# Attention block with LoRA FFN on one core: batch 2's statistics and batch 1's sums with e issued earlier on VectorE and ScalarE

**Trace summary.** The page is one execution under the profiler, slowest core; times in us unless marked ns, Lnnn a source line. Parts: engine busy times, 40 slices in busy tenths (PEclk is TensorE's granted clock), DMA queues, the critical chain, the costliest instruction groups (busy, mean ns, idle before and its releaser), DMA issues.

```text
span 519.7 us, 8246 instructions
## 1 busy us (share of the span) xinstructions
PE 507.3 (98%) x3016; PEld 451.7 (87%) x3016; DVE 364.6 (70%) x825; ACT 276.6 (53%) x588; POOL 377.6 (73%) x228
## 2 busy tenths in 40 slices
PE   7999999968999999999999999999999999999997
PEld 7789888957989899898988989898898989889897
DVE  5768776946668765795848858687666848476594
ACT  3668467255482657547472674816565461735450
POOL 4768927199949968799669987699697976671730
PEclk9999999979999999999999999999999999999999
DMA  8020014000050100501032010501003010100102
GB/s 253 25 81 3 1 48 156 1 40 1 1 203 1 42 0 9 196 1 42 1 104 100 1 41 1 202 2 42 0 1 121 2 41 1 42 0 2 42 0 82
DMA packets 7681, 25.08 MB, mean 48 GB/s; under 512 B 836, under 2 KB 2778, under 8 KB 6746
## 3 DMA queue, kind: packets, MB, share of 16 engines
q1 hardware_dynamic: 7498, 24.54, 13.0%
q10 hardware_dynamic: 144, 0.03, 0.0%
HBM read 16.17 MB, written 8.39 MB: 47 GB/s over the span
## 4 chain that ended last, share of the span: by engine, by line
PE 87%; POOL 6%; DVE 3%; ACT 2%; DMA 1%; issue 1%; POOLq 0%; DVEq 0%
PE o_ps L1200 11%; PE o_ps L1199 10%; PE o_ps L1198 10%; PE g_ps L1070 9%; PE g_ps L1071 9%; PE g_ps L1072 9%; PE s_ps L1070 8%; PE s_ps L1072 8%; PE s_ps L1071 8%; POOL p_lo L532 2%; POOL x_t L518 2%; ACT s L693 1%; POOL xt_lo L524 1%; DMA small<-in_small 1%; PE o_ps L1070 1%
## 5 line engine op out<-in xcount | busy, mean ns | idle before, releaser
L532 POOL TENSOR_TENSOR p_lo<-s,p_hi 128x1024 fp32r<-128x1024 f32 x60 | 143.8, 2429 | 32.2 <-ACT p_hi L700 32.1
L693 ACT ACTIVATE s<-s,e 128x512 f32<-128x512 f32 x128 | 84.1, 713 | 119.0 <-DVE s L922 119.0
L1198 PE MATMUL o_ps<-v_hi,p_hi 128*128 128x258 f32 x480 | 134.9, 281 | 2.1 <-POOL p_lo L532 2.1
L1200 PE MATMUL o_ps<-v_lo,p_hi 128*128 128x256 f32 x480 | 136.1, 283 | 0.0
L1199 PE MATMUL o_ps<-v_hi,p_lo 128*128 128x258 f32 x480 | 135.2, 282 | 0.0
L1198 PEld LDWEIGHTS o_ps<-v_hi,p_hi 128*128 128x128 f32 x480 | 91.3, 190 | 4.2 <-POOL p_lo L532 2.5
L1199 PEld LDWEIGHTS o_ps<-v_hi,p_lo 128*128 128x128 f32 x480 | 91.1, 190 | 1.6
L1200 PEld LDWEIGHTS o_ps<-v_lo,p_hi 128*128 128x128 f32 x480 | 90.2, 188 | 0.0
L881 DVE SCALAR_TENSOR_TENSOR tile_max<-s_ps,e,tile_max 128x512 f32<-128x512 f32 x80 | 59.9, 749 | 35.1 <-PE s_ps L1072 33.4
L1070 PE MATMUL s_ps<-xt_hi,zt_hi 128*128 128x512 f32 x192 | 75.1, 391 | 0.3 <-ACT raw L684 0.3
L1071 PE MATMUL s_ps<-xt_lo,zt_hi 128*128 128x512 f32 x192 | 74.8, 389 | 0.0
(11 more groups left out here) (167 smaller groups left out, 1004.1 us busy)
## 6 DMA issues: line engine op xcount, KB each, us to landing
out<-base SPq DMA_DIRECT2D x15, 512.0 KB, 2.7
x_sb<-in_L_attn_x SPq DMA_DIRECT2D x7, 1024.0 KB, 8.2
x_t<-in_x_t SPq DMA_DIRECT2D x6, 1024.0 KB, 6.2
x_sb<-in_L_attn_x SPq DMA_DIRECT2D x4, 256.0 KB, 5.2
out<-base SPq DMA_DIRECT2D x4, 128.0 KB, 1.9
s<-in_L_attn_wk SPq DMA_DIRECT2D x1, 256.0 KB, 4.5
s<-in_L_attn_wq SPq DMA_DIRECT2D x1, 256.0 KB, 5.0
s<-in_L_attn_wv SPq DMA_DIRECT2D x1, 256.0 KB, 5.2
```

The costliest lines, as they stand in the source:

```text
L532: nc.gpsimd.tensor_tensor(p_pair(g, p_lo_sb, j), s_pair(j), p_pair(g, p_hi_sb, j).bitcast(f32), ALU.subtract).then_inc(p_lo_made, 1)
L693: nc.scalar.activation(s[:, n, :], s[:, n, :], ACT.Exp, bias=e[b % 2][:, n:n + 1]).then_inc(p_made, 1)
L1198: nc.tensor.matmul(o[:, 0:D + ONES], hi, v_hi[i][:, n, 0:D + ONES], start=first, stop=False)
L1200: mm = nc.tensor.matmul(o[:, 0:D], hi, v_lo[i][:, n, :], start=False, stop=last)
```

**Starting point.**

- median of 3 runs: 523.61 us (521.95 to 523.65)
- profiled execution: own time, span: 521.79 us, 519.7 us
- mean granted TensorE clock: 0.993
- busy PE, DVE, ACT, POOL: 507.3 (98%), 364.6 (70%), 276.6 (53%), 377.6 (73%) us
- PEclk by 40th of the span: 9 everywhere but 7 in the ninth slice (104 to 117 us)
- chain that ended last: PE 87%, POOL 6%, DVE 3%, ACT 2%

**Computes.**

```python
xn = layernorm(x)                                  # no gain, no bias
q, k, v = xn @ wq.T + bq, xn @ wk.T + bk, xn @ wv.T + bv
attn = softmax(q @ k.T / 16)
ffn = xn @ W.T + b + xn @ (up_aux @ (lora_up @ (lora_down @ down_aux))).T
out = x + attn @ v + ffn
```

**Patch.** Batch 2's bn_stats go from the end of chunk g = 0 into single places between the tile maxima of g = 0 and g = 1 on VectorE. Its `make_mean_var` stands ahead of the last tile maximum of g = 1, its `make_rstd` ahead of the last `add_first_ffn` on GpSimd, twelve of its sixteen `make_stat_cols` ahead of the loop on ScalarE and the other four inside g = 0, and its `make_stat_row` at the end of g = 0 instead of g = 1. `make_e_sum(1)` and `make_e(1)` on ScalarE stand ahead of the loop. At the head, VectorE makes `xn` of tile 3 ahead of `vf_lo`, GpSimd holds its first products until both of VectorE's first `xn` are made, and two banks of `first_z` are swapped with the waits that go with them. `make_raw(1, 1)` stands one exp earlier, and `shift_raw(1)` ahead of `make_x_bias(1)`.

```diff
-        FIRST_Z_BANKS = (s_ps[0], s_ps[1], o_ps[0], o_ps[1])
+        FIRST_Z_BANKS = (s_ps[0], s_ps[1], o_ps[1], o_ps[0])
@@ gpsimd
             pool.wait_ge(e_row_made, 1)
+            pool.wait_ge(first_xn_made, 2)
             make_first_prod(0, 0)
...
             make_p_lo(0)
+            make_rstd(2)
             add_first_ffn(PAIRS - 1)
             pool.wait_ge(first_ffn_added, PAIRS)
+            shift_raw(1)
             make_x_bias(1)
-            shift_raw(1)
-            make_rstd(2)
             make_p_lo(1)
@@ scalar
-            def make_stat_cols(b):
+            def make_stat_cols(b, quads=range(QUADS)):
...
-                for r in range(QUADS):
+                for r in quads:
...
             make_p(0, 6)
+            make_raw(1, 1)
             make_p(0, 7)
             make_p_hi(0, 3)
-            make_raw(1, 1)
+            make_e_sum(1, range(TILES))
+            make_e(1)
+            make_stat_cols(2, range(QUADS - 1))
 
             for g in range(LAST):
...
-                if c == (0 if b else 1) and b + 2 < B:
+                if b > 0 and c == 0 and b + 2 < B:
                     make_stat_cols(b + 2)
...
                 make_p(g + 1, 4)
+                if g == 0:
+                    make_stat_cols(2, range(QUADS - 1, QUADS))
                 make_groups_hi(b, c, 2)
...
-                if c == 0 and b + 1 < B:
+                if c == 0 and 0 < b < B - 1:
                     make_e_sum(b + 1, range(TILES))
                     make_e(b + 1)
@@ vector
+            make_first_xn(3)
             dve.wait_ge(wv_hi_made, 1)
             nc.vector.tensor_tensor(vf_lo[:, :, 0:D], wv_t_sb, vf_hi[:, :, 0:D].bitcast(f32), ALU.subtract)\
               .then_inc(wv_lo_made, 1)
-            make_first_xn(3)
             turned_lo(0)
...
             for n in range(2, TILES):
                 make_tile_max(0, n)
+                if n == 5:
+                    dve.wait_ge(x_loaded[0], DMA)
+                if n in (5, 6):
+                    make_stats(2, range(n - 5, n - 4))
...
             for i in range(HELD):
                 shift(0, i)
+            make_stats(2, range(2, 5))
             first_v_lo(3)
...
                 for n in range(2, TILES):
                     make_tile_max(g + 1, n)
+                    if g == 0 and n in (4, 5, 6):
+                        make_stats(2, range(n + 1, n + 2))
+                    if g == 0 and n == 6:
+                        make_mean_var(2)
...
-                if g == 1:
-                    make_stat_row(2, 0)
-                    make_stat_row(2, 1)
...
                 if g == 0:
                     nc.vector.tensor_reduce(e_row_sum[:, :], e_row, AXIS, ALU.add).then_inc(e_row_sum_made, 1)
-                    dve.wait_ge(x_loaded[0], DMA)
-                    make_stats(2, range(TILES))
-                    make_mean_var(2)
+                    make_stat_row(2, 0)
+                    make_stat_row(2, 1)
@@ tensor, first_z
                 if k == 2:
+                    pe.wait_ge(ffn_summed, 1)
+                elif k == 3:
                     pe.wait_ge(first_v_lo_made, 3)
-                elif k == 3:
-                    pe.wait_ge(ffn_summed, 1)
```

**After the run.** The edit saved 2.2% of the run time.

The changed kernel takes 510.97 us (median of 4 runs, 510.75 to 511.43); the kernel before, run beside it, 522.78 us (521.94 to 523.65). The ratio is 0.9775, with a 95% interval of 0.9752 to 0.9798: faster by about 11.8 us, where 9.1 us were forecast. The profiled executions differ by 10.8 us of span (519.7 and 508.9 us).

What follows compares the result with a forecast made beforehand. TensorE was taken to bound the kernel nearly everywhere; 3.9 (stop) + 2.6 (slow clock) + 2.1 (p_lo wait) + 0.5 (head) = 9.1 us off 523.6 gave 514.5 us, range 511.5 to 518.5.

Steps and rivals of the forecast that it cites:

- this chain: Chunk g = 1: late rows of batch 2's statistics delay GpSimd's normalization, then ScalarE, VectorE and TensorE; GpSimd idles 11.8 us.
- the term for the head: Ahead of the loop: turning the second pair of tiles starts up to 0.8 us sooner; half counted, 0.5 us off.
- the base: Whole kernel before the change: 523.6 us, from which the forecast gains were subtracted.
- the stop: Late in chunk g = 1: TensorE waits 3.9 us for VectorE's base; predicted to vanish.
- slow clock: TensorE from near 109.3 to 114.6 us: 5.3 us at half speed lose 2.6 us; predicted to vanish.
- the wait for p_lo: After the g = 1 gap: TensorE waits 2.1 us for GpSimd's p_lo; predicted to vanish.
- The strongest way to the other side: Before g = 1's exponentials: ScalarE overrun, 4 us stop, 3 us half-clock, p_lo wait kept; 523 us; same 0.05, slower 0.02.
- the few tenths: Moved work on VectorE and ScalarE: fits idle places nearly exactly; a few tenths of delay there have slack.
- an earlier p_lo(1): GpSimd: with the sums with e no longer ahead of p_hi(1), p_lo(1) starts and ends some 3 us earlier.

**Why the prediction was right in its mechanism and wrong in its size.**

**The main cause.** The change is faster because VectorE makes the rows of batch 2's statistics at 72 us instead of 101.5 us, before GpSimd needs them. With these two transposes alone put back, the changed kernel took 520.81 instead of 510.97 us, and TensorE stopped for 3.9 us and waited 2.7 us for p_lo again. The prediction named this chain (rows, normalization on GpSimd, xt_hi and v_hi on ScalarE, base on VectorE, TensorE), and in the trace after, no wait of TensorE for it is left.

**The steps that failed: the size of the term for the head, and the base.** The forecast of 514.5 us was 3.5 us too long. Of that the base makes 1.8 us (below), the head 0.9 us, and the stop with its slow clock and the wait for p_lo 0.7 us. For the head (the swaps ahead of the loop) the prediction counted 0.5 us, about half of what it saw at the turn of the second pair of tiles, in the belief that loads would take the rest. With the changes at the head alone the span fell by 1.4 us (1.8 us counted from VectorE's first xn, which started 0.4 us later in that execution), and without them the changed kernel took 512.73 us instead of 510.97. The changed kernel's trace places 1.4 us: it is 0.7 us ahead behind the turn, 0.4 more behind the swapped banks of first_z, 0.3 more behind raw(1, 1). Nothing of it was waited for later. The last two were not counted at all. At the turn, the xn of tile 3 on VectorE met a product on GpSimd, in the trace before and then after:

```profile
9.10 1.71 POOL L479 TENSOR_TENSOR prod<-x_t,e_row 128x512 f32<-128x512 f32 x1
...
9.61 1.35 DVE L816 TENSOR_SCALAR x_t<-x_sb,norm_stats,shift_rstd 128x256 f32<-128x256 f32 x1
```

```profile
9.22 0.41 DVE L823 TENSOR_SCALAR x_t<-x_sb,norm_stats,shift_rstd 128x256 f32<-128x256 f32 x1 [0.60 <-POOL shift_rstd L461]
...
9.77 2.85 POOL L479 TENSOR_TENSOR prod<-x_t,e_row 128x512 f32<-128x512 f32 x2 [0.58 <-DVE x_t L823]
```

Beside GpSimd's product the same xn took VectorE 1.35 us, ahead of it 0.41; the new wait on GpSimd keeps the two apart. It is so in all seven traces: 1.35 or 1.36 us in the old order, 0.41 in the new. No run has the new order without the new wait, so how the 0.7 us divide between the two is not shown. The Trainium skill, in "SBUF — State Buffer", section "SBUF: two separate sides", says that VectorE (in some of its operations) and GpSimd lock one pair of ports against each other for a whole instruction; this trace agrees, with 0.41 against 1.35 us.

**The terms of the stop.** The prediction added 3.9 us of stop, 2.6 of slow clock and 2.1 of waiting for p_lo, 8.6 us in all. With batch 2's statistics and the sums with e moved, and the head left as it was, the span fell by 9.0 us, or 9.3 counted from VectorE's first xn. The sum is near, but its middle term is not a term of its own: in the kernel before, from the arrival of the rows at 101.5 us until the end of p_lo(2) at 130.1 GpSimd works without a break (the lines from 106.47 on; none has a wait), and that chain decides when TensorE goes on with the sums.

```profile
99.15 2.36 DVE L866 STREAM_TRANSPOSE prod<-stat_cols 128x1024 f32<-128x1024 f32 x2
...
106.47 2.35 POOL L540 TENSOR_TENSOR s<-raw,tile_max 128x1024 f32<-128x1024 f32 x1
108.78 4.82 POOL L518 TENSOR_TENSOR x_t<-x_t,prod 128x1024 f32<-128x1024 f32 x2
113.56 2.41 POOL L524 TENSOR_TENSOR xt_lo<-x_t,xt_hi 128x1024 fp32r<-128x1024 f32 x1
...
118.21 2.43 POOL L524 TENSOR_TENSOR xt_lo<-x_t,xt_hi 128x1024 fp32r<-128x1024 f32 x1
120.56 9.56 POOL L532 TENSOR_TENSOR p_lo<-s,p_hi 128x1024 fp32r<-128x1024 f32 x4
```

When TensorE was kept busy through the stop, so that its clock stayed at 1.00, the kernel before took 523.68 against 523.44 us, as the 2.6 us came back in a longer wait for p_lo and in a slow clock behind it. Runs of one kernel, that with the rows put back, agree with this: one had a mean granted clock of 0.997 and took 520.66 us, and three with 0.993 took 520.20 to 520.38. Taking away the slow clock alone was worth nothing; taking away the cause of the delay was worth all three. They came to 9.3 us instead of 8.6: 6.7 for stop and slow clock, by how far the same instructions moved ahead, and 2.6 for the wait.

**The base.** This is the larger of the two missed sizes. The sum was read from an execution of 521.8 us and taken off a median of 523.6 us, without a reason for the difference. The kernel before scatters from 521.7 to 524.8 us, in two groups near 522.0 and 523.5 us; the waits were read in one of the lower. The changed kernel's four runs (510.75 to 511.43) show no such groups, so the change takes this difference away too; its cause is not shown. These 1.8 us, and the 1.7 us by which the spans fell more than forecast (10.8 against 9.1), are the whole distance from 514.5 to 511.0 us. Either the head or the base at its measured size would have brought the forecast to 513.6 or 512.7 us.

**The strongest way to the other side** was that the moved work overran ScalarE's gap and made a new stop. It overran the gap, by more than the few tenths that the prediction allowed: ScalarE ended the first twelve copies at 61.7 us, and its first exponential of the next chunk came 1.7 us behind the start of VectorE's shift (60.02 and 61.69) where it was 0.7 us before (61.46 and 62.18). These 1.0 us more had slack, and no wait of TensorE is listed there. But the danger was near. With the sums with e put back behind the first chunk, VectorE stood 7.75 us at the rows, TensorE stopped 5.0 us, and the kernel took 518.58 us. The prediction saw in the early sums only an earlier p_lo(1); their real service is to free the memory that the rows are written into.

**What to carry to other kernels.**

Before adding up stop, slow clock and later wait of one engine, follow the engine that releases the last of these waits: if it works without a break from the first to the last, they are one delay, and only its start is worth moving. When a producer is moved forward, look for what else must be done with its memory first, and move that too. A sum read from one profiled execution is to be taken off the time of that execution, not off a median of another group.

**What the runs showed of the hardware that was not expected.**

The cost of a slow clock depends on what waits behind it. Where nothing did (the sums put back), 4.6 us at 0.50 cost about 2.3 us in full; where GpSimd's chain ended later anyway, none.

Two traces with the same stop of 3.9 us (the head alone; the rows put back) had a granted clock of 0.50, the lower level of 1.2 GHz, for about 7 us in one, from within the stop, and for about 3 us in the other, where it fell about 1.3 us after TensorE had gone on. This need not be a difference of the kernels: the other nine runs with the rows put back had a mean granted clock of 0.990 to 0.993, as nine of ten with the head alone (0.992 to 0.993), and the traced one 0.997. The Trainium skill, "TensorE: Matmul & The Clock Gate", section "What's actually happening", says that the point of the change varies, since the gate's watch does not start anew with a kernel. These two traces agree that it varies; why, no run here shows.

The scatter goes with the wait for GpSimd, as far as these runs show it. The kernels that wait for p_lo(2) spread by 1.5 us or more in 10 to 19 runs (before, 521.7 to 524.8; the head alone, 520.2 to 521.9; rows put back, 520.2 to 523.3; TensorE kept busy, 523.0 to 524.5), those that don't by 0.7 us or less, in only four runs each, the one with a stop and a slow clock elsewhere among them (518.50 to 518.77). That in the longer runs the slow clock falls behind that wait, as it did when TensorE was kept busy, would fit; no trace of a longer run of the kernel before was taken, and the mean granted clock is 0.993 in most runs of both groups, so it stays open.
